# Batch-norm statistics from PSUM and probability scaling on ScalarE in a fused attention, feed-forward and RWKV kernel

## Chip, cores and metric

The kernel runs on the 8 NeuronCores of one Trainium2 chip. Each core takes 2 of the 16 sequences; nothing passes between cores. The metric is the device time of the slowest core in microseconds (us), as the median of several executions. The engines of a core are called TensorE (PE), VectorE (DVE), ScalarE (ACT), GpSimd (POOL) and SyncE (SP, which issues the DMAs).

## The reference

x has 16 sequences of 256 rows and 256 columns, f32. Four residual blocks follow one another, each on a layer-normed x: attention, a gated feed-forward, an RWKV block and the feed-forward again. The change touches attention alone:

```python
qkv = einsum('bsh,oh->bso', layernorm(x), w_qkv)     # 16 q heads, 4 k and 4 v heads of 128
q = layernorm(q, qn_g, qn_b); k = layernorm(k, kn_g, kn_b)   # over the 128 of a head
q = q * cos + rotate_half(q) * sin; k likewise
scores = q @ k.T / sqrt(128), causal
attn = softmax(scores) @ v
x = x + attn_rows @ w_o.T
```

## The kernel before

**Precision.** Every f32 product is made of three passes: each operand is split into a rounded part (hi, made by ScalarE) and a remainder (lo, made by VectorE or GpSimd), and TensorE adds hi*hi, hi*lo and lo*hi.

**Tiles of attention.** `ORDER` lists 8 tiles t, each one group of four q heads with its k and v head, for one of the two sequences. A tile has three units u: u = 0 and u = 1 are the four q heads of the first and second 128 rows, u = 2 is k and v of both row blocks. In the words of the order lists, a tile goes through `project` (TensorE, into one of two PSUM banks), head statistics, `normalise` (ScalarE, PSUM to SBUF), the rotation by `first`, `second` and `rotate` (two products with tables and their sum, VectorE or GpSimd), `turnq` (transposes), `qhi` and `qlo`, `scores`, `maxima`, `exps`, the scaling by the reciprocal of the row sums, `turnp`, `phi` and `plo`, `sums` (probabilities times v), `ohi` and `olo`, and `out`.

**Head statistics before.** The mean over a head is taken out of the weights: as a weight group arrives, `wgsum` sums each head's 128 columns (L991 on VectorE, once L786 on ScalarE) and `wgcen` subtracts the mean (L996), before `wghi` (L791) and `wglo` (L448) split it. What is left is the sum of squares: `square` (L819) squares the bank head by head on ScalarE and reads the accumulator; `power` on GpSimd adds the epsilon (L956) and raises to -0.5 (L958); `normalise` (L840) multiplies each head by its rstd.

**Scaling before.** `rinv` (L1070) takes reciprocals of the row sums, and `norm` (L1077) multiplies all four heads of a row block in one VectorE instruction: 512 wide for the first row block, which sees 128 keys, and 1024 wide for the second. `turnp` (L634) waits for it.

**What sets the order.** Each engine runs its own list of stages, written out in `TENSOR_ORDER`, `SCALAR_ORDER`, `GPSIMD_ORDER` and `VECTOR_ORDER`, strictly one after another; a stage that waits for a semaphore holds up everything behind it on its engine. Shared stages (`first`, `second`, `rotate`, the lo parts) go to whichever of VectorE and GpSimd lists them. `warm` stages (L771) are products of zeros that keep TensorE active where it would wait. All loads go through SyncE's queue in the order x, identity, weight group 0, second x, weight group 1, tables and the rest.

Of the kernel before, what the change touches and what calls it, by code (L numbers as in the profile page):

```python
# [89 lines left out]
def stages_of(text):  # L90
# [10 lines left out]
    turnq.3.1 turnq.3.2 project.4.2 sums.1.0 turnp.2.0 sums.1.1 scores.3.0 turnp.2.1 scores.3.1 project.5.0
    turnp.2.2 turnq.4.0 out.1 scores.3.2 turnq.4.1 sums.2.0 project.5.1 project.5.2 turnq.4.2 sums.2.1
    scores.4.0 scores.4.1 turnp.3.0 project.6.0 turnp.3.1 turnp.3.2 sums.3.0 out.2 scores.4.2 project.6.1
    turnq.5.0 project.6.2 turnq.5.1 turnq.5.2 sums.3.1 turnp.4.0 scores.5.0 turnp.4.1 turnp.4.2 project.7.0
    sums.4.0 out.3 scores.5.1 project.7.1 scores.5.2 sums.4.1 turnq.6.0 project.7.2 turnq.6.1 turnp.5.0
    turnq.6.2 out.4 turnp.5.1 turnp.5.2 sums.5.0 scores.6.0 scores.6.1 sums.5.1 turnq.7.0 scores.6.2 turnq.7.1
    turnq.7.2 out.5 turnp.6.0 turnp.6.1 scores.7.0 turnp.6.2 scores.7.1 fturn.0 sums.6.0 sums.6.1 up.0.0
    scores.7.2 up.0.1 out.6 turnp.7.0 turnp.7.1 turnp.7.2 up.0.2 up.0.3 down.0.0 sums.7.0 down.0.1 sums.7.1
    up.0.4 down.0.2 out.7 up.0.5 up.0.6 down.0.3 down.0.4 fturn.1 up.0.7 down.0.5 up.1.0 up.1.1 down.0.6
    down.0.7 up.1.2 down.1.0 up.1.3 down.1.1 up.1.4 rturn.0.0 down.1.2 up.1.5 down.1.3 up.1.6 down.1.4 up.1.7  # L110
# [97 lines left out]
def kernel_program(nc, x_in, w_group, w_out, rope_in, ident_in, bf_in, w_ffn, w_rwkv, cols_in, out):  # L208
    ctx = ExitStack()

    def sb(name, shape, dt=F32, c=ctx):
# [1065 lines left out]
```

## Time and profile before

| | |
|---|---|
| median of 3 runs | 278.07 us (277.81 to 278.52) |
| the profiled execution | 278.27 us, span of its slowest core 276.5 us (the others 273.8 to 275.9) |
| busy, whole span | PE 260.4, DVE 214.5, ACT 180.5, POOL 115.8 us |
| chain that ended last | PE 75%, DVE 10%, ACT 7%, issue 3%, DMA 2%, POOL 1% |

The span runs from the first to the last instruction of a core; the 1.8 us beyond it lie around the program. Attention fills the stretch up to about 152 us (its last transposes of probabilities), the first feed-forward overlaps its end, RWKV has its waits between 190 and 209 us, and the second feed-forward ends the program. TensorE's granted clock is 1.00 from 21 us on, which is the 2.4 GHz level; between 9 and 13 us and between 16 and 19 us it is 0.50 to 0.75. A busy TensorE is not TensorE at its peak, since the ends of its matmuls are modelled and overlap. Busy time of helpers is read by stretch: only where their wait ends last does it decide.

### The profile page before, as it was taken

The page shows a single profiled execution, that of the slowest core. Times are in us where ns is not written, and L with a number is a line of the kernel's source. Part 1 is how long each engine was busy: PE and PEld are TensorE (multiplying, and loading weights), DVE is VectorE, ACT ScalarE, POOL GpSimd, SP SyncE. Part 2 cuts the span into 40 slices and gives each one's busy share as a digit, 9 for nine tenths or more (in the row PEclk, how much of TensorE's full clock was granted, in tenths as well). Part 3 has the DMA queues.
Part 4 walks back from the last instruction along what each step waited for, and adds up shares of the span by engine and source line. Part 5 has one row for each costly group of instructions (what it writes and reads, how often), then busy time and mean ns, then how long its engine had stood idle before and what let it go on. Part 6 is the DMA issues. An engine that isn't in the chain of part 4 may idle for free.

```text
span 276.5 us, 5495 instructions; the slowest of 8 cores (273.8 to 276.5 us)
## 1 busy us (share of the span) xinstructions
PE 260.4 (94%) x1921; PEld 234.7 (85%) x1921; DVE 214.5 (78%) x442; ACT 180.5 (65%) x593; POOL 115.8 (42%) x119
## 2 busy tenths in 40 slices
PE   6669999998999999999999999999769999999994
PEld 2256778888889899989989999999559999999994
DVE  1798999999986999699997777989899783445322
ACT  1539999996969879697777917457348533433331
POOL 2049489985893764966610321400160101313210
PEclk9779999999999999999999999999999999999999
DMA  5999130000002000020097000000000000000101
GB/s 138 338 282 322 44 114 2 1 1 2 0 1 78 1 2 1 2 76 0 2 241 257 0 2 0 2 0 0 2 0 2 2 0 2 0 2 0 40 0 38
DMA packets 5290, 13.85 MB, mean 50 GB/s; under 512 B 656, under 2 KB 1936, under 8 KB 5264
## 3 DMA queue, kind: packets, MB, share of 16 engines
q1 hardware_dynamic: 5264, 13.51, 15.7%
q8 instruction: 15, 0.25, 0.4%
q14 instruction: 11, 0.09, 0.1%
HBM read 12.99 MB, written 0.52 MB: 49 GB/s over the span
## 4 chain that ended last, share of the span: by engine, by line
PE 75%; DVE 10%; ACT 7%; issue 3%; DMA 2%; POOL 1%; SPq 0%; ACTq 0%
PE bank L204 63%; PE bank L607 5%; PE bank L634 4%; ACT sq L819 2%; DMA wg_raw<-w_group 2%; ACT qn L840 2%; DVE csum L991 1%; PE bank L565 1%; ACT probs L865 1%; DVE wg_lo L448 1%; DVE probs L1077 1%; PE bank L620 1%; PE bank L771 1%; ACT qT_hi L808 1%; DVE wg_raw L996 1%
## 5 line engine op out<-in xcount | busy, mean ns | idle before, releaser
L204 PE MATMUL bank<-xT_hi,fw_hi 128*128 128x256 f32 x128 | 36.2, 283 | 0.0
L204 PE MATMUL bank<-xT_lo,fw_hi 128*128 128x256 f32 x128 | 35.9, 280 | 0.0
L204 PE MATMUL bank<-xT_hi,fw_lo 128*128 128x256 f32 x128 | 35.9, 280 | 0.0
L865 ACT ACTIVATE probs<-bank,negmax 128x128 f32<-128x128 f32 (+1 forms) x64 | 28.4, 508 | 4.5 <-DVE negmax L1064 4.4
L879 ACT ACTIVATE f_h<-bank 128x256 f32<-128x256 f32 x32 | 12.2, 383 | 26.7 <-PE bank L204 24.3
L958 POOL TENSOR_TENSOR rstd<-ve,half 128x4 f32<-128x4 f32 (+1 forms) x24 | 28.0, 1169 | 1.9
L819 ACT ACTIVATE sq<-bank 128x128 bf16<-128x128 f32 x80 | 23.1, 362 | 7.2 <-PE bank L204 7.2
L1111 DVE TENSOR_TENSOR f_h<-f_h,bank 128x256 f32<-128x256 f32 x32 | 13.3, 417 | 18.4 <-ACT f_h L879 18.4
L204 PE MATMUL bank<-wg_hi,xT_hi 128*128 128x512 f32 (+1 forms) x64 | 23.4, 366 | 3.2 <-DVE xT_lo L1036 2.5
L840 ACT ACTIVATE qn<-bank,rstd 128x128 f32<-128x128 f32 x80 | 25.1, 448 | 0.5 <-DVE v_lo L1044 0.5
L204 PEld LDWEIGHTS bank<-xT_hi,fw_hi 128*128 128x128 f32 x128 | 24.1, 188 | 0.1
L204 PEld LDWEIGHTS bank<-xT_lo,fw_hi 128*128 128x128 f32 x128 | 24.1, 188 | 0.1
L204 PEld LDWEIGHTS bank<-xT_hi,fw_lo 128*128 128x128 f32 x128 | 24.1, 188 | 0.0
L485 POOL TENSOR_TENSOR f_h_lo<-f_h,f_h_hi 128x256 fp32r<-128x256 f32 x10 | 8.9, 891 | 35.0 <-ACT f_h_hi L884 35.0
L204 PE MATMUL bank<-wg_lo,xT_hi 128*128 128x512 f32 (+1 forms) x64 | 22.1, 346 | 0.0
L204 PE MATMUL bank<-wg_hi,xT_lo 128*128 128x512 f32 (+1 forms) x64 | 22.1, 345 | 0.0
L884 ACT CAST f_h_hi<-f_h 128x256 fp32r<-128x256 f32 x32 | 12.9, 405 | 12.7 <-PE bank L204 8.3
L819 ACT ACTIVATION_READ_ACCUMULATOR sq<-bank 128x1 f32 x80 | 20.4, 294 | 0.0
L771 PE MATMUL bank<-idle 128*128 128x512 bf16 x65 | 19.1, 448 | 1.3 <-POOL deps L975 1.3
L204 PE MATMUL bank<-qT_hi 128*128 128x128 f32 (+1 forms) x64 | 20.2, 316 | 0.0
L1036 DVE TENSOR_TENSOR pT_lo<-bank,pT_hi 128x512 fp32r<-128x512 f32 x24 | 16.2, 683 | 4.5 <-ACT pT_hi L808 4.5
L204 PE MATMUL bank<-fw_hi,f_h_hi 128*128 128x256 f32 x64 | 18.3, 286 | 0.3 <-DVE f_h_lo L485 0.3
(170 smaller groups left out, 968.2 us busy)
## 6 DMA issues: line engine op xcount, KB each, us to landing
wg_raw<-w_group SPq DMA_DIRECT2D x8, 384.0 KB, 7.6
fw_raw<-w_ffn SPq DMA_DIRECT2D x6, 512.0 KB, 15.8
rw_raw<-w_rwkv SPq DMA_DIRECT2D x6, 512.0 KB, 9.2
wo_raw<-w_out SPq DMA_DIRECT2D x4, 512.0 KB, 6.9
x<-x_in SPq DMA_DIRECT2D x2, 256.0 KB, 5.8
rope<-rope_in SPq DMA_DIRECT2D x1, 512.0 KB, 8.6
out<-x SPq DMA_DIRECT2D x2, 256.0 KB, 2.2
rw_raw<-w_rwkv SPq DMA_DIRECT2D x1, 256.0 KB, 10.8
```

Source lines behind the costliest of these rows:

```text
L204: mm = pe.matmul(out, lhs[a], rhs[b], start=first and n == 0, stop=last and n == 2, skip_group_check=True)
L607: return pe.matmul(o, src, ident[:, :], start=clear, stop=False, is_transpose=True, skip_group_check=True)
L634: mm = pe.transpose(bank[:, h * P:(h + 1) * P], src, ident[:, :])
L771: pe.matmul(G[0][:, :] if tail else W[:, :], idle[:, 0:P], idle[:, :], start=True, stop=True, skip_group_check=True)
L819: a = act.activation(sq[:, u, h * D:(h + 1) * D], bank[:, at:at + D], ACT.Square, accum_out=ssum[:, u, h:h + 1])
L840: a = act.activation(qn[:, u, h * D:(h + 1) * D], bank[:, at:at + D], ACT.Copy, scale=rstd[:, u, h:h + 1])
L865: a = act.activation(probs[:, u, h * keys:(h + 1) * keys], bank[:, h * keys:(h + 1) * keys], ACT.Exp, bias=negmax[:, r:r + 1], accum_out=r ...
L879: act.activation(f_h[:, t % 2, :], G[t % 2][:, 0:SEQ], ACT.Silu).then_inc(silu, 1)
L884: act.copy(f_hs[0][:, d % 2, :], f_h[:, d % 2, :]).then_inc(h_hi, 1)
L958: pool.tensor_tensor(rstd[:, u, 0:n], ve[:, u, 0:n], half[:, 0:n], ALU.pow).then_inc(rstd_ready, 1)
L1036: dve.tensor_tensor(lo, turn_bank(use)[:, 0:width], hi.bitcast(F32), ALU.subtract).then_inc(turned_lo[use[0]], 1)
L1111: dve.tensor_tensor(h, h, G[t % 2][:, SEQ:2 * SEQ], ALU.mult).then_inc(h_made, 1)
```

## The change

Head statistics: weights are no longer summed and centred; `wghi` waits for the load alone. `moment` on VectorE (new) runs a batch-norm statistics instruction for each head on the PSUM bank, aggregates them to mean and variance, scales the variance by 128 (plus epsilon) and changes the sign of the mean. `power` on GpSimd only raises to -0.5, and `shift` (new) multiplies rstd by the negative mean. `normalise` on ScalarE now has a scale and a bias for each head. `square` is gone.

Scaling: `norm` on VectorE is gone; `even` (new) scales the probabilities on ScalarE with one activation for each head, four for each row block, in place; the two row blocks have semaphores of their own.

Orders: all four lists are written anew. GpSimd has 17 of the 24 `second` stages (9 before), 19 of the 24 `rotate` stages (9), 11 of the `first` stages (11), 5 weight-group remainders (4) and 2 remainders of the output weights (none); VectorE has the rest. There are 59 warm matmuls (65).

```diff
+RAW_GROUPS = (0, 1, 2, 3)
+RAW_TILES = [t for t in range(NT) if ORDER[t][0] in RAW_GROUPS]
 SCALAR_ORDER = stages_of("""
-    wgsum.0.1 wghi.0.0 xhi.0 wghi.0.1 wghi.1.0 square.0.0 wohi.0 square.0.1 normalise.0.0 xhi.1 normalise.0.1
+    wghi.0.0 xhi.0 wghi.0.1 wghi.1.0 wghi.1.1 normalise.0.0 xhi.1 wghi.2.0 normalise.0.1 wohi.0 wohi.1 vhi.0
...
                 def turn_probs(t, u):
-                    pe.wait_ge(p_ready, NB * t + min(u, 1) + 1)
+                    pe.wait_ge(p_ready[min(u, 1)], t + 1)
...
                 def wg_round(g, k):
-                    act.wait_ge(centred, NK * g + k + 1)
+                    if g in RAW_GROUPS:
+                        act.wait_ge(wg_loaded[g % WG_BUFS][k], 16 * (g // WG_BUFS + 1))
...
                 def normalise(t, u):
...
+                    if t in RAW_TILES:
+                        act.wait_ge(shift_ready, measured_tiles(t) + u + 1)
                     for h in range(REP if u < 2 else NB):
                         at = h * D if u < 2 else h * 2 * D
+                        if t in RAW_TILES:
+                            a = act.activation(qn[:, u, h * D:(h + 1) * D], bank[:, at:at + D], ACT.Identity,
+                                               scale=rstd[:, u, h:h + 1], bias=minus[:, u, h:h + 1])
+                            continue
...
+                def even(t, b):
+                    act.wait_ge(r_ready, NB * t + b + 1)
+                    for h in range(REP):
+                        pr = probs[:, 1 + h // 2, (h % 2) * SEQ:(h % 2 + 1) * SEQ] if b else probs[:, 0, h * P:(h + 1) * P]
+                        a = act.activation(pr, pr, ACT.Copy, scale=rinv[:, b * REP + h:b * REP + h + 1])
+                    a.then_inc(p_ready[b], 1)
...
+                def shift(t, u):
+                    n = REP if u < 2 else NB
+                    pool.wait_ge(rstd_ready, U * t + u + 1)
+                    pool.tensor_tensor(minus[:, u, 0:n], q_mv[:, u, 0:n, 0], rstd[:, u, 0:n], ALU.mult).then_inc(shift_ready, 1)
...
+                def moment(t, u):
+                    n = REP if u < 2 else NB
+                    count = 3 * (measured_tiles(t) + u)
+                    dve.wait_ge(qkv_ready, U * t + u + 1)
+                    after(dve, qn_ready, U * (t - 1) + u + 1)
+                    bank = A[(U * t + u) % 2]
+                    for h in range(n):
+                        at = h * D if u < 2 else h * 2 * D
+                        a = dve.bn_stats(q_stats[:, u, h, :], bank[:, at:at + D])
+                    a.then_inc(moments, 1)
+                    dve.wait_ge(moments, count + 1)
+                    dve.memset(spare[:, :], 0.0)
+                    for h in range(n):
+                        a = dve.bn_aggr(q_mv[:, u, h, :], q_stats[:, u, h, :])
+                    a.then_inc(moments, 1)
+                    dve.wait_ge(moments, count + 2)
+                    dve.tensor_scalar(qve[:, u, 0:n], q_mv[:, u, 0:n, 1], float(D), D * EPS, ALU.mult, ALU.add)
+                    dve.tensor_scalar(q_mv[:, u, 0:n, 0], q_mv[:, u, 0:n, 0], -1.0, None, ALU.mult).then_inc(moments, 1)
...
-                def norm(t, b):
-                    dve.wait_ge(r_ready, NB * t + b + 1)
-                    keys = (b + 1) * P
-                    pr = probs[:, b:2 * b + 1, :].rearrange("p u (h k) -> p (u h) k", k=keys)
-                    by = rinv[:, b * REP:(b + 1) * REP].unsqueeze(2).broadcast_to([P, REP, keys])
-                    dve.tensor_tensor(pr, pr, by, ALU.mult).then_inc(p_ready, 1)
```

Three places of the new orders, as the engines' instruction lists have them.

VectorE at the start of the program, behind the statistics of the first x. Before (`csum` are the sums of weight columns, L996 centres, L448 is a weight remainder):

```order
L991 TENSOR_REDUCE csum<-wg_raw 128x5
L1021 TENSOR_SCALAR xhat<-x,ln_mv,ln_rstd 128x256 x2
L996 SCALAR_TENSOR_TENSOR wg_raw<-csum,wg_raw 128x640
L1026 MEMSET spare 128x1
L1010 BN_STATS ln_stats<-x 128x6 x2
L1013 MEMSET spare 128x1
L1015 BN_AGGR ln_mv<-ln_stats 128x2 x2
L1028 TENSOR_SCALAR ln_ve<-ln_mv 128x2
L996 SCALAR_TENSOR_TENSOR wg_raw<-csum,wg_raw 128x640
L448 TENSOR_TENSOR wg_lo<-wg_raw,wg_hi 128x768
L991 TENSOR_REDUCE csum<-wg_raw 128x5 x2
```

After (`q_stats`, `q_mv` and `qve` belong to `moment`):

```order
L1085 TENSOR_SCALAR xhat<-x,ln_mv,ln_rstd 128x256 x2
L1100 TENSOR_TENSOR xT_lo<-bank,xT_hi 128x512
L462 TENSOR_TENSOR wg_lo<-wg_raw,wg_hi 128x768
L1090 MEMSET spare 128x1
L1074 BN_STATS ln_stats<-x 128x6 x2
L1077 MEMSET spare 128x1
L1079 BN_AGGR ln_mv<-ln_stats 128x2 x2
L1092 TENSOR_SCALAR ln_ve<-ln_mv 128x2
L1053 BN_STATS q_stats<-bank 128x6 x4
L1056 MEMSET spare 128x1
L1058 BN_AGGR q_mv<-q_stats 128x2 x4
L1061 TENSOR_SCALAR qve<-q_mv 128x4
```

The sums and the centring are gone; the first `moment` stands right behind the statistics of the second x.

ScalarE at the end of attention, around the first SiLU (`f_h`). Before:

```order
L865 ACTIVATE probs,rowsum<-bank,negmax 128x128 x4
L808 CAST oT_hi<-bank 128x512
L865 ACTIVATE probs,rowsum<-bank,negmax 128x256 x4
L879 ACT_TABLE_LOAD
L879 ACTIVATE f_h<-bank 128x256 x2
L884 CAST f_h_hi<-f_h 128x256
```

After (L888 is `even`):

```order
L899 ACTIVATE probs,rowsum<-bank,negmax 128x256 x2
L825 CAST oT_hi<-bank 128x512
L888 ACTIVATE probs<-probs,rinv 128x128 x4
L913 ACT_TABLE_LOAD
L913 ACTIVATE f_h<-bank 128x256
L899 ACT_TABLE_LOAD
L899 ACTIVATE probs,rowsum<-bank,negmax 128x256 x2
L913 ACT_TABLE_LOAD
L913 ACTIVATE f_h<-bank 128x256
```

The second row block's exponentials of the last tile (L899) and its scaling now stand between and behind the first two SiLUs, with two table loads more.

GpSimd at the last tile, up to the root of the first feed-forward's layer norm. Before (`m` are the parts of the rotation, with `tabA` for `first`, `tabB` for `second`, and the sum `m<-m` for `rotate`):

```order
L427 TENSOR_TENSOR m<-qn,tabB 128x2x2x64
L442 TENSOR_TENSOR m<-m 128x256
L413 TENSOR_TENSOR m<-qn,tabA 128x512
L956 TENSOR_TENSOR ve<-ssum,deps 128x2
L958 TENSOR_TENSOR rstd<-ve,half 128x2
L427 TENSOR_TENSOR m<-qn,tabB 128x4x2x64
L413 TENSOR_TENSOR m<-qn,tabA 128x256
L427 TENSOR_TENSOR m<-qn,tabB 128x2x2x64
L442 TENSOR_TENSOR m<-m 128x512
L442 TENSOR_TENSOR m<-m 128x256
```

After:

```order
L427 TENSOR_TENSOR m<-qn,tabA 128x512 x2
L456 TENSOR_TENSOR m<-m 128x512
L997 TENSOR_TENSOR rstd<-qve,half 128x2
L467 TENSOR_TENSOR wo_lo<-wo_raw,wo_hi 128x1024
L441 TENSOR_TENSOR m<-qn,tabB 128x4x2x64
L991 TENSOR_TENSOR minus<-q_mv,rstd 128x2
L456 TENSOR_TENSOR m<-m 128x512
L441 TENSOR_TENSOR m<-qn,tabB 128x2x2x64
L427 TENSOR_TENSOR m<-qn,tabA 128x256
L472 TENSOR_TENSOR fw_lo<-fw_raw,fw_hi 128x1024
L456 TENSOR_TENSOR m<-m 128x256
L472 TENSOR_TENSOR fw_lo<-fw_raw,fw_hi 128x1024
```

More rotation sums stand there, and three remainders of weights 1024 wide (`wo_lo`, `fw_lo`) stand between and behind them.

## Rows read from the trace of the kernel before

**Rows 1.** Busy time of each engine in two stretches (windows; columns named in the first row).
```profile
core 2: us, PE busy (x) PEld busy (x) DVE busy (x) ACT busy (x) POOL busy (x), PEclk, DMA share, GB/s
...
16.00:64.00 48.00, 46.76 (x292) 37.90 (x292) 45.19 (x82) 45.85 (x189) 36.12 (x37) 0.97 0.30 95
64.00:143.00 79.00, 78.03 (x585) 71.77 (x585) 70.66 (x126) 63.45 (x248) 50.60 (x47) 1.00 0.10 29
```

**Rows 2.** Chain of waits, 0 to 20 us: start, us, what.
```profile
9.32 1.67 issue
...
12.06 0.17 DVE ln_ve L1028
...
13.83 1.46 DVE csum L991 x2
...
15.94 2.94 PE bank L204 x6
```

**Rows 3.** Chain of waits, 60 to 70 us.
```profile
62.23 0.18 DVE rinv L1070
...
62.64 2.36 DVE probs L1077
...
65.05 1.09 PE bank L634 x8
```

**Rows 4.** Timeline of ScalarE: start, us, engine, line, operation, tiles, count.
```profile
20.85 0.30 ACT L819 ACTIVATE sq<-bank 128x128 bf16<-128x128 f32 x1
...
21.86 1.19 ACT L840 ACTIVATE qn<-bank,rstd 128x128 f32<-128x128 f32 x4
22.86 0.67 ACT L808 CAST xT_hi<-bank 128x512 fp32r<-128x512 f32 x1
...
40.96 0.65 ACT L865 ACTIVATE probs<-bank,negmax 128x256 f32<-128x256 f32 x1
...
41.41 0.66 ACT L865 ACTIVATE probs<-bank,negmax 128x256 f32<-128x256 f32 x1
...
149.85 1.28 ACT L879 ACT_TABLE_LOAD   x1
...
196.88 1.02 ACT L893 ACTIVATE hT<-bank,cols 128x256 f32<-128x256 f32 x2 [2.94 <-PE bank L565]
197.79 0.61 ACT L920 CAST mix_hi<-mixf 128x512 fp32r<-128x512 f32 x1
```

**Rows 5.** Timeline of VectorE, 10 to 20 us.
```profile
10.99 0.42 DVE L1010 BATCH_NORM_STATS2 ln_stats<-x 128x6 f32<-128x256 f32 x1 [1.67 <-issue]
...
11.33 0.41 DVE L1010 BATCH_NORM_STATS2 ln_stats<-x 128x6 f32<-128x256 f32 x1
11.79 0.18 DVE L1015 BATCH_NORM_AGGREGATE ln_mv<-ln_stats 128x2 f32<-128x6 f32 x1
...
18.90 0.49 DVE L396 TENSOR_TENSOR tabC<-tabC,m 128x128 f32<-128x128 f32 x2
```

**Rows 6.** Groups by line, VectorE: count, busy us, mean ns, idle before.
```profile
L1077 DVE TENSOR_TENSOR probs<-probs,rinv 128x1024 f32<-128x1024 f32 x8 | 11.3, 1418 | 0.1
...
L996 DVE SCALAR_TENSOR_TENSOR wg_raw<-csum,wg_raw 128x640 f32<-128x640 f32 x8 | 6.5, 816 | 0.0
...
L1077 DVE TENSOR_TENSOR probs<-probs,rinv 128x512 f32<-128x512 f32 x8 | 5.4, 680 | 0.0
```

**Rows 7.** Groups by line, GpSimd; the last row is one line's min/median/max ns.
```profile
L958 POOL TENSOR_TENSOR rstd<-ve,half 128x4 f32<-128x4 f32 x16 | 19.1, 1194 | 1.3
...
L413 POOL TENSOR_TENSOR m<-qn,tabA 128x512 f32<-128x512 f32 x10 | 15.1, 1520 | 5.9 <-ACT qn L840 5.8
...
L448 POOL TENSOR_TENSOR wg_lo<-wg_raw,wg_hi 128x768 fp32r<-128x768 f32 x4 | 8.0, 2008 | 7.7 <-ACT wg_hi L791 7.7
...
L458 POOL TENSOR_TENSOR fw_lo<-fw_raw,fw_hi 128x1024 fp32r<-128x1024 f32 x2 | 6.3, 3174 | 0.0
...
L956 POOL TENSOR_TENSOR ve<-ssum,deps 128x4 f32<-128x4 f32 x16 | 5.6, 349 | 16.5 <-ACT sq L819 16.5
...
L413 POOL TENSOR_TENSOR m<-qn,tabA x11: 739/1295/2264, 23.4 to 131.5; 128x512 f32<-128x512 f32 x10, 128x256 f32<-128x256 f32 x1
```

More of the change, by code:

```diff
@@ L101 @@
[L101 to L110, printed above, removed]
@@ new lines @@
+    maxima.2.0 vlo.3 rotate.3.1 maxima.2.1 plo.1.0 plo.1.1 plo.1.2 first.3.2 add.0 rinv.2.0 maxima.2.2 qlo.3.0
+    moment.4.1 rinv.2.1 qlo.3.1 qlo.3.2 moment.4.2 wglo.3.1 second.4.0 wolo.1 olo.1.0 olo.1.1 vlo.4 maxima.3.0
+    moment.5.0 plo.2.0 maxima.3.1 plo.2.1 moment.5.1 rinv.3.0 fwlo.0 first.5.0 maxima.3.2 plo.2.2 qlo.4.0
+    qlo.4.1 moment.5.2 rinv.3.1 first.5.1 qlo.4.2 moment.6.0 vlo.5 olo.2.0 add.1 olo.2.1 rotate.5.1 moment.6.1
+    first.5.2 maxima.4.0 plo.3.0 plo.3.1 maxima.4.1 plo.3.2 add.2 second.5.2 maxima.4.2 qlo.5.0 qlo.5.1 olo.3.0
@@ new lines @@
+    rinv.4.0 rinv.4.1 moment.6.2 qlo.5.2 moment.7.0 olo.3.1 vlo.6 fwlo.2 plo.4.0 maxima.5.0 second.6.2 first.6.2
+    maxima.5.1 plo.4.1 plo.4.2 wolo.2 maxima.5.2 rinv.5.0 add.3 moment.7.1 rinv.5.1 olo.4.0 olo.4.1 qlo.6.0
+    moment.7.2 fwlo.3 qlo.6.1 qlo.6.2 plo.5.0 plo.5.1 maxima.6.0 plo.5.2 vlo.7 maxima.6.1 rinv.6.0 olo.5.0
+    maxima.6.2 olo.5.1 qlo.7.0 rinv.6.1 add.5 qlo.7.1 qlo.7.2 fstat.0 plo.6.0 plo.6.1 maxima.7.0 fxhat.0 plo.6.2
+    fxlo.0 rinv.7.0 maxima.7.1 olo.6.0 maxima.7.2 olo.6.1 gate.0.0 rinv.7.1 gate.0.1 hlo.0.0 plo.7.0 gate.0.2
@@ L301, in kernel_program @@
         turned, turned_hi, turned_lo = ({kind: sem(f"{kind}_{n}") for kind in TURN_KINDS} for n in ("turned", "hi", "lo"))
[L302 removed]
+        s_ready, s_max, s_exp, r_ready = (sem(n) for n in ("s_ready", "s_max", "s_exp", "rinv_ready"))
+        p_ready = [sem(f"p_ready{b}") for b in range(NB)]
         o_projected, wo_added = sem("o_projected"), sem("wo_added")
@@ L346, in rows, with squared, measured_tiles @@
             return x[:, s * NB + b:s * NB + b + n, :].rearrange("p o c -> p (o c)")
+        def squared(t):
+            return U * sum(i not in RAW_TILES for i in range(t))
+        def measured_tiles(t):
+            return U * sum(i in RAW_TILES for i in range(t))
         def flat(t):
@@ L789, in wg_round @@
                 def wg_round(g, k):
-                    act.wait_ge(centred, NK * g + k + 1)
+                    if g in RAW_GROUPS:
+                        act.wait_ge(wg_loaded[g % WG_BUFS][k], 16 * (g // WG_BUFS + 1))
+                    else:
+                        act.wait_ge(centred, NK * sum(i not in RAW_GROUPS for i in range(g)) + k + 1)
                     act.copy(wg[0][:, g % WG_BUFS, k, :], wg_raw[:, g % WG_BUFS, k, :]).then_inc(wg_hi, 1)
```

168 lines of the change are left out of this document (89 added, 79 removed).

## The prediction

> **What bounds the kernel now.** I read the table of stretches first, then the chain of waits at its head and around 60 to 67 us, then single stretches of the instruction timeline for durations, and last the groups by line.
>
> The table of stretches [rows 1] shows two regimes. Between 16 and 64 us TensorE, ScalarE and VectorE are all busy for over 94% of the time, and TensorE's share holds idle-keeping matmuls besides real ones. Between 64 and 143 us TensorE is busy 78.03 of 79.00 us while ScalarE has 63.45, VectorE 70.66 and GpSimd 50.60. So the first regime is a filling pipeline, in which the helpers set the pace, and the second is TensorE's own work. Whatever the change saves in the second on a helper is hidden; what it saves in the first moves everything behind it.
>
> The chain at the head [rows 2] shows what the first projection waits for: VectorE waits 1.67 us for the second sequence of x, measures it until 12.23, then centres a weight half, sums two more (1.46 us for two) and rounds, and TensorE starts at 15.94. The chain around 62 us [rows 3] shows where the fill ends: VectorE takes the reciprocal of tile 1's second row block at 62.23, scales the probabilities from 62.64 to 65.00, and only at 65.05 does TensorE turn them. From there it is TensorE without a gap. I therefore ask one question: when does the step that answers to 65.05 come, and can the helpers keep up behind it?
>
> **The change, part by part, in the fill.** VectorE's list is compared from the point that both versions share: the end of the second x statistics at 12.23, which waits for a load and not for work [rows 2]. From there to the reciprocal at 62.23 it took 50.0 us [rows 2, 3].
>
> Taken out of that list by my count of both orders: 5 sums of weights at 0.73 (half of 1.46, [rows 2]) = 3.7; 6 centrings at 0.82 [rows 6] = 4.9; 3 scalings of probabilities, two at 0.68 and one at 1.42 [rows 6] = 2.8; two 1024-wide remainders, priced like the 1024-wide scaling, 2.8; three 768-wide ones at 1.05 (between the two widths) = 3.2; four 512-wide operations net (rotation parts, one remainder of o, one of x that now comes earlier) at 0.68 = 2.7; three 256-wide at half of that, 1.0. That is 21.1. A VectorE duration overlaps its neighbour by 0.08 (0.42 long, the next 0.34 later, [rows 5]), so for the 21 whose full duration I used 1.7 comes off: 19.4.
>
> Put in: 8 statistics of four heads and 3 of two. No row shows a 128-wide statistics instruction from PSUM. The 256-wide one steps by 0.34, and two 128-wide operations of another kind take 0.49 together [rows 5]. So one 128-wide step lies between 0.17 (half of 0.34) and 0.34; I take 0.21, by the 128-wide row. Around it, the measured pattern of two statistics, two aggregates and a variance runs from 10.99 to 12.23 [rows 2, 5], 1.24, of which 0.68 are the two statistics, so 0.56 is fixed; two more aggregates add 0.09 each (half of the row's 0.18) and the new sign change 0.08. A four-head tile costs 0.84 + 0.56 + 0.18 + 0.08 = 1.66 (1.50 to 2.18), a two-head one 1.06 (0.98 to 1.32). Sum 16.5 (14.9 to 21.4).
>
> VectorE's reciprocal then comes at 12.23 + 50.0 - 19.4 + 16.5 = 59.3 (57.7 to 64.2). Instead of 2.36 us of VectorE there follows the ScalarE scaling, four 256-wide activations with one per-partition scale. A 128-wide one with a scale steps by 0.25 (four between 21.86 and 22.86), a 256-wide exponential with its sum by 0.45 [rows 4]; I take 0.36, so 1.44 (1.0 to 1.8). With about 0.3 for the reciprocal and the handover TensorE turns the block at 61.0 instead of 65.05: 4.0 us earlier (5.9 earlier to 1.3 later).
>
> ScalarE must not be later. From its first square to the last exponential of tile 1 it was busy throughout, some 43 us of the 45.85 in that stretch [rows 1]. It loses 12 squares, 8 at 1.01 and 4 at half (20.85 to 21.86, [rows 4]) = 10.1. It gains three scalings, 1.0 + 1.44 + 1.44 = 3.9. Its 38 normalising activations now carry a bias beside the scale: two 256-wide activations with both take 0.91 (196.88 to 197.79, [rows 4]), 0.455 each, against my 0.36 for one pointer, so 0.10 each (0 to 0.20) = 3.8. Net 2.4 less, starting some 3 us earlier than before: it ends near 56 and is not the last.
>
> The first projection no longer waits for sums and centring, so it can start well before 15.94. I cost that at nothing by itself, because VectorE's statistics behind it cannot start before 12.23.
>
> **Behind 61 us.** TensorE's work is the same, so 278.27 - 4.0 = 274.3, if it still runs without gaps. Over 64 to 143 us [rows 1]: ScalarE, 63.45 - 10.1 (12 squares) + 4.2 (42 normalisings) + 13.2 (the 11 scalings before the last tile's) = 70.8 of 79. VectorE, 70.66 - 10.5 (10 scalings) + 18.6 (13 statistics) - 7.8 (10 wide and 3 narrow rotation parts) = 71.0, and some 0.6 of remainders. GpSimd, 50.60 + 20.6: from tile 3 to tile 7's last rotation its list holds 10 wide parts more at 1.52, 3 narrow at half and one 1024-wide remainder at 3.17 [rows 7], 71.2; the 24 sign products replace 24 additions of the same shape (0.35, [rows 7]). All three reach 90%, above anything they had there, but below the 94 to 96% that VectorE and ScalarE reached between 16 and 64 us. So I take no gap, without much room. A weight remainder on GpSimd, at 2.01 [rows 7] against about 1.0 on VectorE, stands in the same sum.
>
> GpSimd's price hangs on what runs beside it: one multiplication there has a median of 1.295 and a longest of 2.264 us, and VectorE's 1024-wide scaling, 1.42 in the mean, took 2.36 at 62.64 [rows 3, 6, 7]. The Trainium skill (SBUF — State Buffer, "SBUF: two separate sides") says that a VectorE operation with two SBUF inputs and a GpSimd operation exclude each other, and that the later one blocks until the earlier ends. The rows agree in kind. By the rule GpSimd's operations become shorter here, since VectorE gives up 16 scalings, 8 centrings and 18 rotation parts, all with two SBUF inputs, for reads of PSUM; at the median GpSimd would need nearer 65 than 71 us, and the time would be the same 274.3, with more room.
>
> **Rivals.** GpSimd becomes the bound (slower): its rotations, now 19 of 24, come late for TensorE's turns. For it: the 90%, an order that puts 1024-wide remainders between rotations of the last tile, and the stretched operations [rows 7]. Against: fewer two-input operations on VectorE. If a helper can be used for 94% as VectorE was [rows 1], 74.3 us fit; from durations 5% above my price it decides, and at 12% above, 79.7/0.94 = 84.8 us, 5.8 late: 280.1.
>
> The table loads are exposed: ScalarE's list now has exponentials of the last tile between the first two SiLUs, two loads more at 1.28 us each [rows 4], just where TensorE goes from attention to the feed-forward part. I cover them with the output projection and two feed-forward steps, some 6 us of TensorE work that stand there. If that cover is gone: 274.3 + 2.6 = 276.9. The Trainium skill (ScalarE: Activation LUTs, "What ACT_TABLE_LOAD costs") gives 2.66 us for a switch, with a drain of 1.38 beside the load; by that the two would be 5.3 and the time 279.6. The row of before has the load at 1.28; whether a drain follows two switches so close together no row tells.
>
> The statistics are dear: at 0.29 a step instead of 0.21 a four-head tile costs 2.0 and the fill's sum 19.8, 3.3 more, and the gain is 0.7: 277.6, no change that can be told.
>
> More is won: statistics at the low end and the cheap scaling bring 5.9, 272.4; if VectorE's idle time in the fill (2.8 of 48, [rows 1]) shrinks too, 271 to 272.
>
> **How the numbers follow.** Forecast 274.3, chance 0.52, own range 272.3 to 276.5; GpSimd 0.14; table loads 0.12; dear statistics 0.10; more won 0.12. The profiled execution had 278.27, 0.2 above the median of 278.07; a measurement of this kernel tells 0.3% from no change, 277.2 to 278.9. Faster: 0.50 + 0.10 + 0.02 + 0.12 = 0.74; same: 0.01 + 0.02 + 0.05 + 0.02 = 0.10; slower: 0.01 + 0.03 + 0.12 = 0.16. The range 271.5 to 278.5 leaves out most of GpSimd's case and the end of the case in which more is won.
>
> **What would show it.** Right: the reciprocal of tile 1's second block near 59, its turn near 61, TensorE without a gap from there to the feed-forward part, statistics of four heads in about 1.7 us, the normalising step near 0.35. Wrong: TensorE waiting for rotations on GpSimd (first rival), for the last tile's scalings behind two loads (second), a statistics step of 0.3 (third). If the turn comes at 61 and the end is not 4 us earlier, the loss lies behind 64 us, and the step "no gap" has failed.

## The result, and the profile after

The changed kernel takes 280.5 us (280.47 to 280.74, four runs) against 278.16 us of the kernel before on the same chip: a ratio of 1.0086, with 1.0069 to 1.0103 as its 95% interval. It is slower by 0.9%, where 274.3 us had been forecast. In some executions the cores of one die had a lower granted clock and the time was some per cent longer; the times and ratios here leave those out. The page of the profiled execution opens with its span and the busy time of the engines, and the table of stretches answers to [rows 1], with the same columns:

```profile
span 278.7 us, 5609 instructions; the slowest of 8 cores (276.9 to 278.7 us)
...
PE 260.1 (93%) x1915; PEld 233.9 (84%) x1915; DVE 210.7 (76%) x621; ACT 191.6 (69%) x489; POOL 131.4 (47%) x141
```

```profile
16.00:64.00 48.00, 43.36 (x272) 34.93 (x273) 45.44 (x174) 42.63 (x115) 39.19 (x41) 0.96 0.31 97
64.00:143.00 79.00, 77.74 (x583) 71.64 (x582) 70.98 (x209) 71.11 (x213) 60.69 (x62) 1.00 0.08 23
```

GpSimd, ScalarE and VectorE did take over what the change gave them, and over 64 to 143 us ScalarE (71.11) and VectorE (70.98) have nearly the sums that were worked out ahead (70.8 and 71.0); GpSimd has 60.69 instead of 71.2. But TensorE's busy time between 16 and 64 us has fallen from 46.76 to 43.36, and only 1.4 of these 3.4 us are idle-keeping matmuls that are no longer there (6.50 and 5.08 us of them in that stretch). It idles the 3.4 us longer in that stretch.

**Where the time went.** Start times of the two traces don't compare directly, because TensorE's list is ordered anew. What compares is the time that TensorE has lost up to a step: the step's start in the trace less the matmuls that stand ahead of it in that kernel's own list, each at the step between two neighbouring rows of its width (0.23 us for 512 columns, 0.12 for 256, 0.11 for 128; the idle-keeping ones count as lost). Worked out that way, in us, for the profiled core:

```
lost by TensorE up to                        before   after
first rotation turn of tile 0                 22.0    18.4
first rotation turn of tile 1                 24.9    22.1
last rotation turn of tile 1                  24.9    23.8
first rotation turn of tile 3 (about 70 us)   27.0    26.0
first rotation turn of tile 7 (about 133 us)  27.5    26.9
last turn of probabilities, tile 6            27.5    27.9
last turn of probabilities, tile 7            27.7    29.65
second turn of x, feed-forward part           27.6    29.95
first turn of the RWKV part                   27.5    29.9
```

The changed kernel is 3.6 us ahead at its first turn, has 1.0 left of it at the end of the fill, 0.6 at tile 7, and is 2.4 behind at the end of attention, about the difference of the two times (2.3). So there are two losses: one inside the fill, one around 136 to 158 us.

Both profiled cores are the slowest of their eight. In the changed kernel this core has a granted clock of 0.77 between 18 and 24 us, the seven others 1.00, and it has lost 1.6 to 1.9 us more than they have at its first turn already. What does not hang on this is the loss between two steps: from the first rotation turn of tile 0 to that of tile 3 the changed kernel loses 7.5 to 8.2 us on its eight cores, the kernel before 3.7 to 5.0.

**The loss inside the fill.** The instruction timeline of VectorE (start, us taken, engine, line, operation, tiles), with GpSimd's below it for the same moments. L1061 and L1062 close the statistics of one group of heads, on 4 or 2 numbers per partition; ln_ve is the same kind of operation for the statistics of x:

```profile
12.25 1.76 DVE L1092 TENSOR_SCALAR ln_ve<-ln_mv 128x2 f32<-128x2 f32 x1
...
26.98 0.17 DVE L1061 TENSOR_SCALAR qve<-q_mv 128x4 f32<-128x4 f32 x1
...
31.27 1.10 DVE L1061 TENSOR_SCALAR qve<-q_mv 128x4 f32<-128x4 f32 x1
...
43.04 1.31 DVE L1062 TENSOR_SCALAR q_mv<-q_mv 128x4 f32<-128x4 f32 x1
...
61.06 1.14 DVE L1061 TENSOR_SCALAR qve<-q_mv 128x2 f32<-128x2 f32 x1
```

```profile
12.13 1.85 POOL L462 TENSOR_TENSOR wg_lo<-wg_raw,wg_hi 128x768 fp32r<-128x768 f32 x1 [1.69 <-ACT wg_hi L808]
...
31.05 1.29 POOL L441 TENSOR_TENSOR m<-qn,tabB 128x512 f32<-128x512 f32 x1
...
43.05 1.28 POOL L427 TENSOR_TENSOR m<-qn,tabA 128x512 f32<-128x512 f32 x1
...
59.78 2.40 POOL L467 TENSOR_TENSOR wo_lo<-wo_raw,wo_hi 128x1024 fp32r<-128x1024 f32 x1
```

Undisturbed, at 26.98, such an operation takes 0.17 us. At 31.27 it takes 1.10 and ends at 32.37, and the GpSimd multiplication that runs beside it, begun at 31.05, ends at 32.34. The same pairs stand at 43.04 (ends 44.35; GpSimd 44.33), 61.06 (62.20; 62.18) and 12.25 (14.01; 13.98). VectorE does not share with GpSimd there, it waits until GpSimd's operation has ended, and everything behind it on VectorE's list waits too. The row of the kernel before that I had priced the pattern by [rows 2, 5] has its ln_ve at 0.17: no GpSimd operation ran beside it. Over the 48 operations of the changed kernel the excess over 0.17 and 0.16 sums to 7.5 us, 4.5 of it before 62 us, with another 1.6 at 12.25.

**The loss at the end of attention.** Between the first and the second turn of tile 7's probabilities TensorE loses 1.4 to 1.5 us on every core of the changed kernel and nothing in the kernel before. ScalarE's timeline, answering to the one table load at 149.85 in [rows 4], and what TensorE waited for there (engine and line waiting, releaser, us, times, longest):

```profile
149.32 1.28 ACT L913 ACT_TABLE_LOAD   x1
150.62 0.39 ACT L913 ACTIVATE f_h<-bank 128x256 f32<-128x256 f32 x1
151.02 1.28 ACT L899 ACT_TABLE_LOAD   x1
152.31 0.48 ACT L899 ACTIVATE probs<-bank,negmax 128x256 f32<-128x256 f32 x1
...
153.35 1.28 ACT L913 ACT_TABLE_LOAD   x1
154.65 0.38 ACT L913 ACTIVATE f_h<-bank 128x256 f32<-128x256 f32 x1
154.93 1.69 ACT L888 ACTIVATE probs<-probs,rinv 128x256 f32<-128x256 f32 x4
```

```profile
PE bank L206 <- DVE f_h L1169: 1.3, 1, 1.3
```

Three loads stand between 149.32 and 154.63. The first SiLU ends at 151.01, the second begins at 154.65 instead of right behind it, and VectorE multiplies its result from 155.06 on. TensorE, which needs that product, runs out of work at 154.25 and starts again at 155.54.

### The profile page after: what moved, and what is told of

The parts are those of the page before. It is cut to its first block, busy times and chain, and to the rows that moved or that the text cites. A ratio compares the mean times of both kernels' runs of the same rounds, so it can differ in the third digit from the quotient of the medians.

```text
span 278.7 us, 5609 instructions; the slowest of 8 cores (276.9 to 278.7 us)
## 1 busy us (share of the span) xinstructions
PE 260.1 (93%) x1915; PEld 233.9 (84%) x1915; DVE 210.7 (76%) x621; ACT 191.6 (69%) x489; POOL 131.4 (47%) x141
## 4 chain that ended last, share of the span: by engine, by line
PE 59%; DVE 20%; ACT 12%; issue 7%; POOL 1%; DVEq 0%; ACTq 0%; POOLq 0%
PE bank L206 50%; DVE q_stats L1053 3%; PE bank L785 3%; ACT probs L899 3%; ACT probs L888 2%; PE bank L648 2%; DVE negmax L1128 2%; PE bank L621 2%; PE bank L579 2%; DVE qT_lo L1100 2%; DVE q_mv L1058 2%; DVE q_mv L1062 1%; ACT qn L863 1%; DVE m L427 1%; ACT L913 1%
## 5 line engine op out<-in xcount | busy, mean ns | idle before, releaser
L499 POOL TENSOR_TENSOR f_h_lo<-f_h,f_h_hi 128x256 fp32r<-128x256 f32 x9 | 7.4, 820 | 68.9 <-ACT f_h_hi L918 68.9
L863 ACT ACTIVATE qn<-bank,minus,rstd 128x128 f32<-128x128 f32 x80 | 30.8, 471 | 6.2 <-POOL minus L991 5.2
L997 POOL TENSOR_TENSOR rstd<-qve,half 128x4 f32<-128x4 f32 (+1 forms) x24 | 25.8, 1074 | 11.4 <-DVE q_mv L1062 11.2
L899 ACT ACTIVATE probs<-bank,negmax 128x128 f32<-128x128 f32 (+1 forms) x64 | 26.7, 438 | 2.3 <-DVE negmax L1128 2.2
L888 ACT ACTIVATE probs<-probs,rinv 128x128 f32<-128x128 f32 (+1 forms) x64 | 23.8, 466 | 1.0 <-DVE rinv L1135 1.0
L456 POOL TENSOR_TENSOR m<-m 128x512 f32<-128x512 f32 (+1 forms) x19 | 20.8, 1099 | 5.5 <-DVE m L427 3.7
L441 POOL TENSOR_TENSOR m<-qn,tabB 128x512 f32<-128x512 f32 (+1 forms) x17 | 20.2, 1191 | 6.1 <-ACT qn L863 3.9
L785 PE MATMUL bank<-idle 128*128 128x512 bf16 x59 | 17.5, 452 | 1.3 <-POOL deps L1019 1.3
L1053 DVE BATCH_NORM_STATS2 q_stats<-bank 128x6 f32<-128x128 f32 x80 | 17.9, 280 | 0.9 <-PE bank L206 0.9
```

The lines of the kernel that those rows point to most:

```text
L441: eng.tensor_tensor(o[:, :, ::-1, :], q, b, ALU.mult).then_inc(split("second", t, u)[0], 1)
L456: eng.tensor_tensor(m1[:, u, 0:n], m1[:, u, 0:n], m2[:, u, 0:n], ALU.add).then_inc(split("rotate", t, u)[0], 1)
L785: pe.matmul(G[0][:, :] if tail else W[:, :], idle[:, 0:P], idle[:, :], start=True, stop=True, skip_group_check=True)
L863: a = act.activation(qn[:, u, h * D:(h + 1) * D], bank[:, at:at + D], ACT.Identity, scale=rstd[:, u, h:h + 1], bias=minus[:, u, h:h + 1])
L888: a = act.activation(pr, pr, ACT.Copy, scale=rinv[:, b * REP + h:b * REP + h + 1])
L899: a = act.activation(probs[:, u, h * keys:(h + 1) * keys], bank[:, h * keys:(h + 1) * keys], ACT.Exp, bias=negmax[:, r:r + 1], accum_out=r ...
```

## The experiments

All times are medians; the ratio to the kernel before is of runs on the same chip. The chips differ, and the kernel before had medians of 277.7 to 278.2 on them, so differences of two times below are good to some 0.3 us. Twelve kernels ran:

```
                                               us      ratio   95% interval
changed kernel                               280.50   1.0086  1.0069 to 1.0103
1  statistics closed without the waits       277.79   0.9995  0.9978 to 1.0012
2  last exponentials ahead of the SiLUs      278.18   1.0014  0.9997 to 1.0030
3  scalings in the order of the turns        280.46   1.0088  1.0064 to 1.0111
4  last rotation ahead of a remainder        280.28   1.0081  1.0062 to 1.0101
5  1 and 2                                   276.65   0.9951  0.9934 to 0.9968
6  1 and 2, root ahead of a remainder        275.87   0.9933  0.9918 to 0.9948
7  6, four scalings on VectorE again         278.18   1.0012  0.9992 to 1.0031
8  5, all scalings on VectorE again          294.12   1.0567  1.0522 to 1.0612
9  3 and 4                                   280.71   1.0103  1.0089 to 1.0116
10 1, 2, root, 3 and 4                       275.68   0.9938  0.9919 to 0.9957
11 10, one weight piece later on ScalarE     276.23   0.9942  0.9924 to 0.9960
12 that piece later, changed kernel else     280.96   1.0111  1.0095 to 1.0127
```

**1. Are the waits in the small operations the loss in the fill?** The two closing operations get another form: the variance and a constant beside it are summed, the sign comes from a maximum over one element. (The factor of the head width goes into the tables of q instead.)

```diff
-dve.tensor_scalar(qve[:, u, 0:n], q_mv[:, u, 0:n, 1], float(D), D * EPS, ALU.mult, ALU.add)
-dve.tensor_scalar(q_mv[:, u, 0:n, 0], q_mv[:, u, 0:n, 0], -1.0, None, ALU.mult).then_inc(moments, 1)
+dve.tensor_reduce(qve[:, u, 0:n], q_mv[:, u, 0:n, 1:3], AX.X, ALU.add)
+dve.tensor_reduce(q_mv[:, u, 0:n, 0], q_mv[:, u, 0:n, 0:1], AX.X, ALU.max, negate=True).then_inc(moments, 1)
```

> The two small closing operations of each q, k statistics (scale and add for the variance, sign of the mean) become sums and maxima over one or two neighbouring elements; the rest is as in the changed kernel (280.5). Theory A: in the changed kernel these operations, 0.17 us where undisturbed, lie until the GpSimd operation beside them ends (up to 1.31 us; 7.6 us too long over 48 of them, some 4.5 before 62 us), and the new form does not wait. Then they take 0.17 each, VectorE reaches the reciprocal of tile 1's second block at about 55.7 instead of 60.1, and the time is 276.5 to 278.5. Theory B: ScalarE and GpSimd are as late as VectorE in the fill, or the waits come with any form: the time stays above 279.7.

Measured: 277.79, 2.7 us less (2.5 by the two ratios). Groups by line (count, busy us, mean ns, idle before), first of the changed kernel, then of this one:

```profile
L1061 DVE TENSOR_SCALAR qve<-q_mv 128x4 f32<-128x4 f32 x16 | 6.8, 426 | 0.6
...
L1062 DVE TENSOR_SCALAR q_mv<-q_mv 128x4 f32<-128x4 f32 x16 | 4.3, 268 | 0.0
```

```profile
L1064 DVE TENSOR_REDUCE qve<-q_mv 128x4 f32<-128x8 f32 x16 | 2.6, 161 | 0.6
...
L1065 DVE TENSOR_REDUCE q_mv<-q_mv 128x4 f32<-128x4 f32 x16 | 2.4, 150 | 0.0
```

The mean of the first operation falls from 426 to 161 ns, though GpSimd is as busy beside it as before (41.34 us between 16 and 64 us, 39.19 in the changed kernel). TensorE's lost time at tile 3 falls from 26.0 to 23.6 on the profiled cores; 0.8 of that is lost ahead of the first rotation turn, where the changed kernel's core had the lower clock. From that turn to tile 3's TensorE loses 5.9 us on every core instead of 7.5 to 8.2, and the 0.7 that it lost from there to tile 2's turns is gone too. Theory A holds: the form waits, not VectorE as such. That 4.5 us of waits gave back some 2.3 in all says that the other helpers are close behind: VectorE's reciprocal comes at 57.9 on the profiled core, not at 55.7, and just before it VectorE stood idle 0.79 us for a rounding of ScalarE.

**2. Are the table loads exposed?**

```diff
-... exps.7.1 ohi.6.1 even.7.0 silu.0.0 exps.7.2 silu.0.1 ...   (ScalarE)
+... exps.7.1 ohi.6.1 even.7.0 exps.7.2 silu.0.0 silu.0.1 ...
```

> ScalarE's last exponentials (tile 7, third unit) stand ahead of the first SiLU again, so that the two added table loads go; nothing else differs from the changed kernel (280.5). Theory A (the loads are exposed): TensorE's lag behind the kernel before grows from 0.75 to 2.75 us between 152 and 164 us because of them, so the time is 278.0 to 279.0. Theory B (TensorE has other work there and the lag comes from ScalarE's scalings): 280.0 or more.

Measured: 278.18, 2.3 less (2.0 by the two ratios), in theory A's range. Between the turns of tile 7's probabilities TensorE now loses nothing on any core. One load is left on ScalarE's timeline there, and TensorE's list of waits between 140 and 160 us is empty:

```profile
148.51 0.47 ACT L898 ACTIVATE probs<-bank,negmax 128x256 f32<-128x256 f32 x1
...
149.09 1.28 ACT L912 ACT_TABLE_LOAD   x1
150.38 0.66 ACT L912 ACTIVATE f_h<-bank 128x256 f32<-128x256 f32 x2
151.34 1.71 ACT L887 ACTIVATE probs<-probs,rinv 128x256 f32<-128x256 f32 x4 [0.30 <-DVE rinv L1134]
```

**3, 4 and 9. What does TensorE wait for at tile 6?** The lost time grows by 0.94 us at the first turn of tile 6's probabilities (139.31). Two suspects stand close together: ScalarE, which scales the second row block (needed second) before the first, and GpSimd, which rotates tile 7's last unit behind a 2.4 us weight remainder.

```diff
-... even.6.1 even.6.0 ...        (ScalarE; the same in tiles 1 to 5)
+... even.6.0 even.6.1 ...
-... first.7.2 fwlo.4 rotate.7.2 fwlo.5 ...   (GpSimd)
+... first.7.2 rotate.7.2 fwlo.4 fwlo.5 ...
```

> In tiles 1 to 6 ScalarE scales the first row block before the second, the order in which TensorE turns them; nothing else differs from the changed kernel (280.5). Theory A: TensorE's first turn waits for the second of two scalings (63.41 for a scaling begun at 60.43), so the first turn comes some 1.5 us earlier in each tile, and the time falls by 0.5 to 1.5 us. Theory B: the turns come in one piece anyway and the work between covers it: within 0.3 us of 280.5.

> GpSimd finishes the last rotation of tile 7 before a 1024-wide weight remainder (2.40 us) instead of behind it; nothing else differs from the changed kernel (280.5). Theory A (GpSimd is late for the last turn): the turn that came at 137.9 comes about 2 us earlier, and the 1.5 us that TensorE loses between 136 and 140 us go: 279.0 to 279.5. Theory B: ScalarE's eight scalings before 139.3 hold TensorE at the same place: within 0.4 us of 280.5.

> The changed kernel (280.5) with both edits that did nothing alone: ScalarE scales the first row block before the second in tiles 1 to 6, and GpSimd rotates tile 7's last unit before the weight remainder. Theory A: at 138 to 139 us TensorE has two waits side by side, one for the rotation and one for ScalarE's scaling, each covering for the other; with both gone the 0.95 us that TensorE loses at that turn of tile 6 go, 279.3 to 279.8. Theory B: neither is on the path, or a third thing (the SiLU part behind) takes it up: 280.2 or more.

Measured: 280.46, 280.28 and 280.71, none of them a change that can be told, singly or together. In the third, TensorE's timeline shows where the gain went:

```profile
137.94 0.38 PE L621 MATMUL bank<-ident,tabC 128*128 128x128 f32 x2
138.16 0.38 PE L621 MATMUL bank<-ident,m 128*128 128x128 f32 x2
138.38 0.60 PE L648 MATMUL bank<-ident,probs 128*128 128x128 f32 x4
139.58 0.63 PE L648 MATMUL bank<-ident,probs 128*128 128x128 f32 x4 [0.60 <-DVE qT_lo L1100]
```

The first turn starts at 138.38 without a wait, but the next has to wait 0.60 for VectorE's remainder of q of tile 7, second unit. The changed kernel has that remainder at the same place, on VectorE's timeline behind the addition to x that follows the output projection:

```profile
138.14 0.69 DVE L1140 TENSOR_TENSOR x<-bank,x 128x512 f32<-128x512 f32 x1 [1.91 <-PE bank L206]
138.75 1.23 DVE L1100 TENSOR_TENSOR qT_lo<-bank,qT_hi 128x512 fp32r<-128x512 f32 x2
```

The first of these two remainders ends at 139.43, 0.17 after ScalarE's last scaling (139.26). So two chains end almost together there, and to shorten ScalarE's alone can gain little. The rounding that this remainder needs had ended on ScalarE at 136.49; VectorE stood idle 1.91 us for the addition ahead of it. Theory B in all three.

**11 and 12. Is the wait at tile 6 the sum of ScalarE's work before?** A 1.08 us weight rounding is taken out of ScalarE's work at 128.6 and put behind tile 6's turns.

```diff
-... phi.5.1 fwhi.5 phi.5.2 ... phi.6.2 exps.7.0 ...         (ScalarE)
+... phi.5.1 phi.5.2 ... phi.6.2 fwhi.5 exps.7.0 ...
-... fwlo.5 froot.0 ...                                      (GpSimd)
+... froot.0 fwlo.5 ...
```

> As the run with all five edits (275.68), and ScalarE rounds the last feed-forward weight piece (1024 wide, 1.08 us) after the turns of tile 6 instead of among those of tile 5, where it works without a gap up to the scalings that TensorE waits for; GpSimd takes the root for the feed-forward part ahead of that piece's remainder. Theory A (ScalarE's sum of work up to tile 6's scalings is what TensorE waits for there, since neither their order nor the rotation mattered): 0.6 to 1.0 us less, 274.7 to 275.1. Theory B (the wait only moves to a later turn): within 0.3 us of 275.68.

> The same single move (last feed-forward weight piece rounded behind tile 6's turns) in the changed kernel (280.5) without the other edits. Theory A: 279.5 to 279.9, as TensorE's loss of 0.95 us at tile 6's first turn goes. Theory B (the exposed table loads behind take up what is won): 280.2 or more.

Measured: 276.23 and 280.96, no gain in either: each is some 0.5 above the run it is compared with, in run 11 outside both ranges, but the intervals overlap. ScalarE's timeline in run 12 says why nothing is won:

```profile
129.00 0.43 ACT L847 CAST v_hi<-bank 128x256 fp32r<-128x256 f32 x1
130.40 0.37 ACT L898 ACTIVATE probs<-bank,negmax 128x128 f32<-128x128 f32 x1 [0.96 <-DVE negmax L1127]
...
136.28 2.88 ACT L887 ACTIVATE probs<-probs,rinv 128x256 f32<-128x256 f32 x8
139.05 0.36 ACT L824 CAST qT_hi<-bank 128x256 fp32r<-128x256 f32 x1
```

ScalarE now idles 0.96 us for the maxima of tile 6's scores and runs without a pause from 130.40 until its scalings end at 139.16. What stands ahead of those maxima on ScalarE does not matter for the turn. In run 11, which scales in the order of the turns, the scalings end at 137.60 and TensorE's wait of 0.60 ends at 137.94 with VectorE's remainder (137.80), as in runs 3, 9 and 10. So the 0.94 us have two causes side by side, ScalarE's chain from the maxima to the scalings and VectorE's remainder behind the addition. To put that remainder ahead of the addition was not tried, so what it would give is not shown.

**5, 6 and 10. Do the two gains add, and what is left at the head?** Run 5 has both edits. Run 6 also lets GpSimd take the root of x's second statistics before a weight remainder; run 10 adds 3 and 4.

```diff
-lnroot.0 wglo.0.0 wglo.1.0 lnroot.1 power.0.0 ...   (GpSimd)
+lnroot.0 wglo.0.0 lnroot.1 wglo.1.0 power.0.0 ...
```

> Both edits that moved the time so far at once: the statistics closed by sums over neighbouring elements (277.79 alone) and the last exponentials ahead of the first SiLU (278.18 alone). Theory A, the two losses are separate (waits of VectorE from the fill on, loads at the end of attention), so the gains add up: 280.5 - 2.7 - 2.3 = 275.5, 275.0 to 276.0, below the kernel before (278). Theory B, they are one loss seen twice, as the second only takes up slack that the first made: about 277.5.

> As the run with both edits, and GpSimd takes the second root of the input normalisation ahead of a 768-wide weight remainder (1.85 us) instead of behind it, so that VectorE's small operation at 12.3, which took 1.76 us instead of 0.17, meets an idle GpSimd. Theory A (the fill starts where VectorE ends there): VectorE's first q, k statistics begin some 1.2 us earlier, and the time is 0.5 to 1.2 us below the run with both edits. Theory B: the weight remainder, 0.7 us later, or the transfers set the start: within 0.3 us of it.

> All five edits: statistics closed without waiting operations, exponentials ahead of the first SiLU, GpSimd's root ahead of the weight remainder (these three together gave 275.87), scalings in the order of the turns, last rotation ahead of the remainder. Theory A (the two waits at tile 6's turn are the last 0.95 us that the changed order loses): 274.7 to 275.2. Theory B (they are covered): 275.6 to 276.1.

Measured: 276.65, 275.87, 275.68. Run 5 lies between its theories. The time is that of the slowest of eight cores, and in run 5's profiled execution they ended between 272.6 and 275.2. Two of them, in the table of stretches at the head:

```profile
core 2: us, PE busy (x) PEld busy (x) DVE busy (x) ACT busy (x) POOL busy (x), PEclk, DMA share, GB/s
...
18.00:24.00 6.00, 6.00 (x31) 3.58 (x28) 4.88 (x24) 6.00 (x14) 3.47 (x5) 0.79 1.03 355
```

```profile
18.00:24.00 6.00, 5.91 (x33) 4.12 (x33) 5.86 (x22) 5.71 (x10) 3.91 (x6) 1.00 1.03 348
```

Core 2 has a granted clock of 0.79 between 18 and 24 us, core 5 has 1.00, and it ends 2.6 us earlier. On both TensorE had waited for the second sequence of x just before, 2.00 us on core 2 and 1.88 on core 5. On these two, VectorE's list is late by ln_ve, which takes 1.70 and 1.59 there, because GpSimd's remainder runs beside it. It is not the only cause of the wait: on core 0 ln_ve took 0.17, and TensorE waited 2.16 us all the same and had a clock of 0.81. With the root first, ln_ve takes 0.17 on all eight cores:

```profile
13.02 0.17 DVE L1094 TENSOR_SCALAR ln_ve<-ln_mv 128x2 f32<-128x2 f32 x1
```

```profile
13.27 0.70 POOL L984 TENSOR_TENSOR ln_rstd<-ln_ve,half 128x2 f32<-128x2 f32 x1 [4.83 <-DVE ln_ve L1094]
13.94 1.83 POOL L461 TENSOR_TENSOR wg_lo<-wg_raw,wg_hi 128x768 fp32r<-128x768 f32 x1
```

TensorE's wait is 1.53 us on that core, the granted clock between 18 and 24 us is 1.00 on all eight cores, and they end between 272.5 and 273.8. So the gains of 1 and 2 do add where the clock stays up. Over all executions, cores with a mean clock of 0.996 or more end at these medians: changed kernel 277.2, run 1 275.0, run 2 275.3, run 5 273.3, run 6 273.4. That is 2.2 and 1.9 us for the two edits alone and 3.9 for both. Run 6 gains nothing on such cores, so its 0.8 us lie within theory A's range, but not by the earlier start of the fill that theory A gave as the reason: 26 of 96 cores were below 0.996 in run 5, and 2 of 48 in run 6. What decides between the two clocks, with waits so close, these runs do not show. In its profiled execution the changed kernel had the lower clock on one core, the one that set its time: 278.7 us at a granted clock of 0.77 in that stretch, against 276.9 to 277.6 on the seven at 1.00. Run 10 is not to be told from run 6, as runs 3, 4 and 9 would have it. Runs 6 and 10 beat both kernels: 0.6 to 0.7% below the kernel before.

**7 and 8. Should the scalings have stayed on VectorE?**

```diff
-... even.4.0 ...          (ScalarE; run 7: tiles 4 to 7, first block; run 8: all 16)
-... rinv.4.0 ...          (VectorE)
+... rinv.4.0 norm.4.0 ...
```

> As the run with the root moved, and the probabilities of the first row block of tiles 4 to 7 are scaled by VectorE again in one 512-wide operation (0.68 us) instead of by ScalarE in four (1.3 us). Theory A (ScalarE, at 48.9 of 53 us the fullest helper between 90 and 143 us, is what TensorE's gaps there wait for): 0.3 to 1 us faster than without. Theory B (TensorE does not wait for it after the edits): within 0.3 us. Theory C (VectorE is no less full and two-input operations wait for GpSimd): slower by 0.5 or more.

> As the run with both edits, but all 16 scalings of probabilities are VectorE's again (0.68 and 1.42 us each, 16.8 in all) and ScalarE's 64 (24 us) are gone; the order is else the same. Theory A (moving the scalings was needed, since the statistics fill VectorE): the fill loses the 2.8 us of its three scalings and the stretch to 143 us has VectorE at 81 of 79 us, so the time is at least 4 us above the run with both edits. Theory B (ScalarE was the bound): within 1 us of it or faster.

Measured: 278.18, 2.3 slower than run 6 (theory C), and 294.12, 17.5 slower than run 5 (theory A, and far beyond its 4). Two scalings of run 7, and run 8's stretch from 64 to 143 us:

```profile
118.12 0.69 DVE L1144 TENSOR_TENSOR probs<-probs,rinv 128x512 f32<-128x512 f32 x1
...
131.68 1.79 DVE L1144 TENSOR_TENSOR probs<-probs,rinv 128x512 f32<-128x512 f32 x1
```

```profile
64.00:143.00 79.00, 70.20 (x491) 64.03 (x490) 72.97 (x213) 50.74 (x148) 53.94 (x55) 0.96 0.05 15
```

The 512-wide scaling takes 0.69 where GpSimd is idle. At 131.68 it takes 1.79: GpSimd's multiplication of 131.64 ends at 132.93, and 0.54 later so does the scaling. In run 8 TensorE is down to 70.20 of 79 us, and ScalarE to 50.74. In these orders the statistics on VectorE thus depend on the scalings being ScalarE's. The order of runs 7 and 8 was not worked out anew around the scalings, so part of the 17.5 may be the order's. Part may be the clock: its mean over the whole program is 0.98 to 0.99 on the cores of run 8's profiled execution, 0.99 to 1.00 in run 5's (estimate of its share, from 0.018 of 290 us: 5 us at most).

## Why the prediction was wrong

The forecast of 274.3 missed 280.5 by 6.2 us. Of these, 2.9 arose up to the handover at the end of the fill, where TensorE was to turn at 61.0, and 3.4 behind it (3.9 of lost time, where the kernel before has 0.5).

**The view of the fill held.** Up to 64 us the helpers set the pace; run 1 shows it for the changed kernel, since taking waits out of VectorE's list, 4.5 us of them in the fill, moved the end by 2.2 to 2.7.

**The sum of VectorE's list** came out near, by errors that cancel. The reciprocal was forecast at 59.3 and came at 60.16 on the profiled core, at 58.3 to 59.0 on the seven cores at a clock of 1.00. A four-head statistic was priced at 1.66 from start to end and takes 1.57 undisturbed, with steps of 0.20 where 0.21 was taken; a two-head one takes 1.04 against 1.06. But up to the reciprocal the profiled core has 5.1 us of waits in ln_ve and the small closing operations, and they stood in no term of the sum. The rest of the list was thus 4.3 us shorter than priced. Of that, 1.8 are the 8 and 3 statistics, whose successors start 1.48 and 0.95 after them; where the other 2.5 lie stays open. The step that failed is "0.56 is fixed", which carried a price from a place where GpSimd was idle to 24 places; at 14 of them a GpSimd operation was running and VectorE waited for it.

Of the shared port the prediction used one half only. The Trainium skill (SBUF — State Buffer, "SBUF: two separate sides") names, beside VectorE operations with two SBUF inputs, those in a mode that uses both ports, and says that whichever of VectorE and GpSimd comes first keeps the other out for its whole instruction. The traces agree for the scale-and-add with one input, which ended within 0.03 us of GpSimd's operation in all four pairs above; the reduction with one input (0.16) and the reciprocal (0.17 in the mean of 16) did not wait. In which mode an operation runs no row shows. I had taken the Trainium skill's rule in the direction that favours the change, GpSimd's operations getting shorter, which they did: L427's 512-wide multiplication has a mean of 1.31 us where the like had 1.52 [rows 7], and the 1024-wide remainder 2.38 where it had 3.17, which is part of why GpSimd came to 60.7 instead of 71.2 us.

**The handover** missed by 2.9 us. The second row block of tile 1 was to be turned at 61.0; its turn came at 63.9. 0.9 of that is the reciprocal, 0.4 the scaling itself (1.81 for four at 48.05, priced at 1.44 from an exponential's step and a narrow one), and the rest is that ScalarE scales both blocks in one go, eight in 2.93 us from 60.43, while TensorE turns the first block first, without a pause between the two blocks:

```profile
63.41 1.70 PE L648 MATMUL bank<-ident,probs 128*128 128x128 f32 x12
```

That was to be read from the two orders, and I followed one block alone. Run 3 puts it right and gains nothing, so it was not on the path once the rest was late. On the seven cores at a clock of 1.00 the turn came at 62.0 to 62.8, so more than 1 us of the 2.9 is the lower clock of the core that set the time; the sum had no term for it.

**"No gap" behind 61 us** failed. Lost time grows by 3.9 us from tile 3 on, where the kernel before loses 0.5: 0.7 by tile 2's turns, 0.94 at tile 6, some 1.6 at the table loads, the rest behind them. The busy sums of ScalarE and VectorE were right within 0.3 us and told nothing of this; VectorE's is right by luck, as it holds 3.0 us of the waits as busy time. A helper at 90% can still be late at the one place where TensorE needs it: ScalarE's scalings and VectorE's remainder at tile 6.

**The rivals** were priced well and combined badly. Exposed loads were to cost 2.6; run 2 says 1.9 to 2.3. The cover that I had named, the output projection and two feed-forward steps, runs out at 154.25, 0.8 before VectorE can begin the second product. The Trainium skill (ScalarE: Activation LUTs, "What ACT_TABLE_LOAD costs") counts a drain of 1.38 us to each load; here the next operation follows a load of 1.28 after 0.02, and the two cost 2.3 us together at most, where that rule gave 5.3, so the drain does not show. Dear statistics were priced at 3.3 for 2.0 a piece (their own terms, 8 at 1.98 and 3 at 1.22, give 19.5 and 3.0); with their waits the eight four-head ones of the fill average 1.99, by another mechanism than the one in the text. Both came at once: 274.3 + 3.3 + 2.6 = 280.2, and 280.5 was measured. That this sum fits so well is luck in part: with both undone, and the head repaired, the time is 275.9, still 1.6 above the forecast, and 0.94 of that is the wait at tile 6. I had treated them as exclusive cases with a chance each, and no part of the range stood for both. GpSimd as the bound, to which I had given the largest chance among them, did not happen.

## What to carry to other kernels

When an operation is moved next to a busy GpSimd, price it by rows in which GpSimd is busy; a duration from an idle stretch is only the lower bound, and for a tiny VectorE operation that waits, as the scale-and-add did here, the rest of the GpSimd operation comes on top (1.1 us more beside one of 1.28, 1.6 beside one of 1.85). Where the small operation cannot be moved, another form of it may not wait (here a reduction for a scale-and-add, 2.2 to 2.7 us of 280). Rivals that sit at different places add, so the range has to hold their sum.

## What the runs showed of the hardware that was not expected

A one-input scale on 4 numbers per partition took up to 1.31 us on VectorE and ended with the GpSimd operation beside it; a reduction over the same numbers took 0.15 to 0.16. And one core in eight at a granted clock of 0.77 for 6 us, after a wait of 2.06 us on TensorE, ended 1.1 to 1.8 us behind the others and set the time of the whole program. Another core of the same execution waited 2.37 us at that place and kept 1.00; with waits of 1.53 to 1.57 us, in run 6, all eight kept 1.00.
